# Three changes to a DLRM tower on eight cores: spreads ahead of the layer 2 steps, the parts of x0 laid out by row, 20 of 24 units on VectorE

## The chip, the cores and the metric

The kernel runs on the 8 cores of one Trainium2 chip. The batch of 1024 samples is split, 128 samples a core; the cores exchange nothing. The metric is the device time in microseconds of the slowest core, the median over the runs.

## What is computed

```python
e = stack([tbl_f[ids[:, f]] for f in range(24)], axis=1)     # (1024, 24, 16), float32
X0 = Xk = e                                                   # batch, features, 16 dims
for W in (W0, W1, W2):                                        # 64 outputs each
    Wr = W.reshape(24, H_prev, 64)                            # H_prev = 24, 64, 64
    Xk = einsum('bfd,bhd,fho->bod', X0, Xk, Wr)
    outs.append(Xk.sum(axis=2))
z = concatenate(outs, axis=1)                                 # (1024, 192)
h = relu(concatenate([z, dense_ctx], axis=1) @ W_top1 + b_top1)
h = relu(h @ W_top2 + b_top2)
y = h @ W_top3
```

Each of the three layers multiplies every feature of x0 with every row of the layer before, dimension by dimension, and sums the products with weights.

## The kernel before

It is written by hand, one instruction stream for each engine, with semaphores between them. Within an engine everything runs in the written order, so a wait holds up all that stands behind it. "c" is one of two halves of the core's samples, "u" one of two chunks of a half: 32 samples x 16 dimensions = 512 columns, a bank of PSUM.

**The head.** GpSimd gathers 24 features in six quads of four. VectorE splits each quad (`split`, L583 to L589) into three bfloat16 parts whose sum is the float32 value and writes them to `embedded_parts`, in which one partition is a sample. `transpose_parts` (L339) brings them into rows: for each of the 16 dimensions d a matmul has the 96 part-rows of d as its weights and one to three copies of the identity as its moving operand, four d to a bank. ScalarE and VectorE (`copy_parts`, L594) cast the four banks to `x0_parts`. TensorE then forms layer 1 out of spreads and squares (L351, L361, L603, L370) and ScalarE copies its result, x1, to `x1_twice`, 64 rows written twice. `keep_warm` (L329) fills gaps of TensorE with matmuls whose result nobody reads.

**Layer 2.** Its 24 features are 12 tiles of two, taken in six pairs q of tiles for each half c. A unit is (c, q, u). For each unit TensorE spreads the two tiles (two matmuls of 512 columns, L380, from 32 partitions each), so that every feature stands in 64 rows; the spread is multiplied with `x1_twice`; and `layer2(c, q, a)` multiplies tile a of both units of a pair with its weights and adds to `x2_ps` (L415, two matmuls, each of which the profile records as two).

- VectorE's units: `spread_for_dve` writes one of two slots of `spread_ps` and waits until the product two before is made; `product` (L612) reads the slot from PSUM and writes one of 8 places of `products`.
- GpSimd can't be given PSUM here: `spread_for_pool` writes `x1_ps`, ScalarE copies it to `pool_spread`, and GpSimd multiplies that (L291) into one of 4 places of `pool_products`. The next spread for GpSimd waits for that copy.
- `POOL_PAIRS` are the pairs of GpSimd, `PAIR_ORDER` is the order of pairs in each half. With (4, 5) GpSimd has 8 units and VectorE 16.

GpSimd's own order is: the block-diagonal x0 of half 0 (L281), its products of half 0, the sums z1 of half 0 (L307), the block of half 1, its products and sums of half 1.

**Layer 3.** When a half of x2 is complete, ScalarE copies it, `transpose_groups` (L424), `interact` (L437, L438) and `sum_z3` (L449) follow; those of half 0 stand between the layer 2 steps of half 1. The tail is layer 3 of half 1 and the three matrices of the tower (L553 to L568).

Of the kernel before, what the change touches and what calls it, by code (L numbers as in the profile page):

```python
# [27 lines left out]
BF16 = mybir.dt.bfloat16  # L28
# [5 lines left out]
P = 128  # L34
BATCH, FEATURES, DIM, HIDDEN = 1024, 24, 16, 64
SAMPLES = BATCH // CORES
QUAD = 4
# [9 lines left out]
PARTS = 3  # L47
# [20 lines left out]
POOL_PAIRS = (4, 5)  # L68
PAIR_ORDER = ((0, 1, 2, 3, 4, 5), (0, 4, 1, 2, 5, 3))
# [18 lines left out]
def dlrm_cin_tower(nc, ids, tables, w0, w0_mirror, w1, w2, top1, top1_bias, top2, top2_bias, top3,  # L88
                   dense_t, identity, select_g, select_f, select_h, sum_h, same_sample, out):
    with ExitStack() as ctx:  # L90
        def sb(name, shape, dtype=F32):
            return ctx.enter_context(nc.sbuf_tensor(name, shape, dtype))
# [13 lines left out]
        embedded_parts = sb("embedded_parts", [P, QUAD_PAIRS, PAIR_ROWS, DIM], BF16)  # L106
# [158 lines left out]
        def _(pool):  # L265
# [46 lines left out]
            product(0, 4, 0)  # L312
            product(0, 4, 1)
# [4 lines left out]
            product(1, 4, 0)  # L318
            product(1, 4, 1)
# [5 lines left out]
        def _(pe):  # L325
# [6 lines left out]
            def transpose_parts():  # L332
# [3 lines left out]
                for d in range(DIM):  # L336
# [3 lines left out]
                                          embedded_parts[:, :, :, d].rearrange("p j r -> p (j r)"),  # L340
# [145 lines left out]
            pe.wait_ge(w1_loaded, 16 * 2 * NJ)  # L486
            layer2(0, 0, 0)
            spread_for_dve(0, 1, 0)
            layer2(0, 0, 1)
            spread_for_dve(0, 1, 1)  # L490
            spread_for_pool(0)
            layer2(0, 1, 0)
            spread_for_dve(0, 2, 0)
            spread_for_pool(1)
            layer2(0, 1, 1)
            spread_for_dve(0, 2, 1)
            spread_for_pool(2)
            layer2(0, 2, 0)
            spread_for_dve(0, 3, 0)
            spread_for_pool(3)  # L500
            layer2(0, 2, 1)
            spread_for_dve(0, 3, 1)
            spread_for_pool(4)
            layer2(0, 3, 0)
            spread_for_dve(1, 0, 0)
            spread_for_pool(5)
            layer2(0, 3, 1)
            spread_for_dve(1, 0, 1)
            spread_for_pool(6)
            layer2(0, 4, 0)  # L510
            spread_for_dve(1, 1, 0)
            spread_for_pool(7)
            layer2(0, 4, 1)
            spread_for_dve(1, 1, 1)
            layer2(0, 5, 0)
            layer2(0, 5, 1)
            layer2(1, 0, 0)
            spread_for_dve(1, 2, 0)
# [3 lines left out]
            transpose_groups(0, 1)  # L522
            spread_for_dve(1, 2, 1)
            layer2(1, 4, 0)
            layer2(1, 4, 1)
# [3 lines left out]
            layer2(1, 1, 0)  # L529
            spread_for_dve(1, 3, 0)  # L530
            interact(1, range(CHUNK_G))
            layer2(1, 1, 1)
# [3 lines left out]
            sum_z3(0)  # L536
            layer2(1, 5, 0)
            layer2(1, 5, 1)
            layer2(1, 3, 0)
            layer2(1, 3, 1)  # L540

# [302 lines left out]
```

## Time and profile before

| | |
|---|---|
| runs | 104.87, 106.16, 106.55 us; median 106.16 |
| profiled execution | 106.11 us, of which the span of the slowest core is 104.3 |
| spans of the 8 cores | 102.3 to 104.3 us |
| busy: TensorE 65%, its weight loads 27% | 67.7 and 28.5 us |
| busy: GpSimd 51%, VectorE 37%, ScalarE 30% | 53.6, 38.6 and 31.2 us |

The span is from the first to the last instruction on the slowest core; the time also has what lies around it, here 1.8 us. In the names of the profile digits are left out: `x_ps` is any of `x1_ps` and `x2_ps`, and `z_tree` is `z1_tree`. Matmul ends are modelled, so the distance from one start to the next tells more than a matmul's length.

### The profile page before, as it was taken

The page shows a single profiled execution, that of the slowest core. Times are in us where ns is not written, and L with a number is a line of the kernel's source. Part 1 is how long each engine was busy: PE and PEld are TensorE (multiplying, and loading weights), DVE is VectorE, ACT ScalarE, POOL GpSimd, SP SyncE. Part 2 cuts the span into 40 slices and gives each one's busy share as a digit, 9 for nine tenths or more (in the row PEclk, how much of TensorE's full clock was granted, in tenths as well). Part 3 has the DMA queues.
Part 4 walks back from the last instruction along what each step waited for, and adds up shares of the span by engine and source line. Part 5 has one row for each costly group of instructions (what it writes and reads, how often), then busy time and mean ns, then how long its engine had stood idle before and what let it go on. Part 6 is the DMA issues. An engine that isn't in the chain of part 4 may idle for free.

```text
span 104.3 us, 1083 instructions; the slowest of 8 cores (102.3 to 104.3 us)
## 1 busy us (share of the span) xinstructions
PE 67.7 (65%) x398; PEld 28.5 (27%) x399; DVE 38.6 (37%) x71; ACT 31.2 (30%) x59; POOL 53.6 (51%) x47
## 2 busy tenths in 40 slices
PE   0000000000699699999959595699997999977992
PEld 0000000000244484222201111112223446616980
DVE  0028313303030344676754554847745062011021
ACT  4000101101010147566771333735232220044031
POOL 0878777777776002700000189999999993000000
PEclk9999999999999999999985999999999999999999
DMA  1799960000000242000000000000000000000000
GB/s 26 182 238 234 251 126 7 6 6 6 6 8 8 76 47 28 0 6 3 0 0 0 0 0 0 0 0 0 0 0 0 6 0 0 3 3 0 6 0 0
DMA packets 5704, 3.35 MB, mean 32 GB/s; under 512 B 3425, under 2 KB 5234, under 8 KB 5698
## 3 DMA queue, kind: packets, MB, share of 16 engines
q1 hardware_dynamic: 4928, 3.08, 12.3%
q0 software_dynamic: 768, 0.20, 2.6%
q8 instruction: 3, 0.05, 0.2%
q14 instruction: 3, 0.02, 0.1%
q10 hardware_dynamic: 2, 0.00, 0.0%
HBM read 3.08 MB, written 0.20 MB: 31 GB/s over the span
## 4 chain that ended last, share of the span: by engine, by line
POOL 37%; PE 32%; issue 20%; DMA 4%; ACT 4%; DVE 1%; POOLq 0%; DVEq 0%
POOL embedded L268 22%; POOL pool_products L291 11%; PE x_ps L415 9%; PE spread_ps L339 3%; PE x_ps L370 3%; PE x_ps L449 3%; PE x_ps L351 2%; PE spread_ps L361 2%; POOL z_tree L307 2%; DMA embedded<-in_tbl,ids_sb 2%; POOL block_x L281 2%; DMA ids_sb<-in_ids 2%; PE x_ps L329 1%; ACT squares L666 1%; ACT x_twice L666 1%
## 5 line engine op out<-in xcount | busy, mean ns | idle before, releaser
L268 POOL DMA_INDIRECT embedded<-in_tbl,ids_sb x24 | 23.4, 975 | 9.2 <-issue 7.0
L329 PE MATMUL x_ps<-select_tile,ident_bf 128*128 128x512 bf16 x34 | 9.5, 432 | 27.0 <-DMA embedded<-in_tbl,ids_sb 27.0
L291 POOL TENSOR_TENSOR pool_products<-pool_spread,x_twice 128x1024 f32<-128x1024 f32 x8 | 18.7, 2356 | 16.1 <-ACT pool_spread L666 16.1
L612 DVE TENSOR_TENSOR products<-spread_ps,x_twice 128x1024 f32<-128x1024 f32 x16 | 19.5, 1224 | 16.0 <-PE spread_ps L380 16.0
L415 PE MATMUL x_ps<-products,w_sb 128*64 128x512 f32 x64 | 18.2, 653 | 4.4 <-DVE products L612 4.4
L329 PEld LDWEIGHTS x_ps<-select_tile,ident_bf 128*128 128x128 bf16 x35 | 3.7, 110 | 31.8 <-issue 28.9
L666 ACT ACTIVATE pool_spread<-x_ps 128x1024 f32<-128x1024 f32 x8 | 8.2, 1024 | 10.4 <-PE x_ps L380 10.4
L281 POOL TENSOR_TENSOR block_x<-grouped_x,mask 128x1536 f32<-128x1536 f32 x2 | 5.7, 2840 | 7.6 <-DMA grouped_x<-x_groups 7.6
L666 ACT ACTIVATE embedded_df<-embedded 128x64 f32<-128x64 f32 x6 | 2.2, 360 | 24.2 <-DMA embedded<-in_tbl,ids_sb 24.2
L603 DVE TENSOR_TENSOR squares<-squares,spread_ps 112x1024 f32<-112x1024 f32 (+2 forms) x6 | 7.3, 1220 | 4.5 <-PE spread_ps L361 3.1
L415 PE MATMUL x_ps<-pool_products,w_sb 128*64 128x512 f32 x32 | 8.1, 606 | 0.7 <-POOL pool_products L291 0.7
L583 DVE CAST embedded_parts<-embedded 128x64 bf16<-128x64 f32 x6 | 1.2, 201 | 19.4 <-DMA embedded<-in_tbl,ids_sb 19.4
L666 ACT ACTIVATE squares<-x_ps 112x512 f32<-112x512 f32 (+2 forms) x12 | 6.5, 593 | 4.3 <-PE x_ps L351 4.3
L415 PEld LDWEIGHTS x_ps<-products,w_sb 128*64 128x64 f32 x64 | 4.3, 140 | 10.4 <-issue 5.0
L370 PE MATMUL x_ps<-squares,w_sb 112*64 112x512 f32 (+2 forms) x24 | 6.5, 618 | 0.0
L380 PE MATMUL spread_ps<-x_parts,select_tile 32*128 32x512 bf16 x32 | 6.4, 398 | 0.0
L666 ACT ACTIVATE x_twice<-x_ps 64x512 f32<-64x512 f32 x8 | 4.7, 591 | 1.3 <-PE x_ps L370 1.1
L380 PEld LDWEIGHTS spread_ps<-x_parts,select_tile 32*128 32x128 bf16 x32 | 1.5, 91 | 13.2 <-issue 10.7
L380 PE MATMUL x_ps<-x_parts,select_tile 32*128 32x512 bf16 x16 | 4.1, 379 | 0.0
L666 ACT ACTIVATE z<-x_ps 64x32 f32<-64x32 f32 (+2 forms) x5 | 1.0, 200 | 10.2 <-PE x_ps L449 5.6
L666 ACT ACTIVATE x<-x_ps 128x256 f32<-128x256 f32 x4 | 2.1, 613 | 5.5 <-PE x_ps L415 5.5
L351 PE MATMUL x_ps<-x_parts,select_left 96*128 96x512 bf16 x12 | 3.6, 380 | 0.0
(73 smaller groups left out, 73.0 us busy)
## 6 DMA issues: line engine op xcount, KB each, us to landing
top_sb<-in_top SPq DMA_DIRECT2D x1, 512.0 KB, 5.0
w_sb<-in_w SPq DMA_DIRECT2D x5, 96.0 KB, 4.0
select_f_sb<-in_select_f SPq DMA_DIRECT2D x1, 448.0 KB, 4.2
embedded<-in_tbl,ids_sb POOLq DMA_INDIRECT x24, 2.4
w_sb<-in_w SPq DMA_DIRECT2D x1, 384.0 KB, 4.3
top_z<-in_top SPq DMA_DIRECT2D x1, 256.0 KB, 4.7
select_g_sb<-in_select_g SPq DMA_DIRECT2D x1, 192.0 KB, 5.0
x_groups<-embedded_df SPq DMA_DIRECT2D x1, 192.0 KB, 1.9
```

What stands on the lines that cost most here:

```text
L268: nc.gpsimd.indirect_dma_start(out=embedded[:, f, :], out_offset=None, in_=tables[f], in_offset=bass.IndirectOffsetOnAxis(ap=ids_sb[:, f:f ...
L281: nc.gpsimd.tensor_tensor(block_x0[:, g, 1:, :], grouped_x0[:, g, :].unsqueeze(3).broadcast_to(shape), mask[:].unsqueeze(1).unsqueeze(1).b ...
L291: nc.gpsimd.tensor_tensor(pool_products[:, n % POOL_RING], pool_spread[:, n], x1_twice[:, c, u].unsqueeze(1).broadcast_to([P, 2, BANK]), A ...
L329: nc.tensor.matmul(x1_ps[:, 0], ident_bf16[:, 0], select_tile[:].rearrange("p f h -> p (f h)")[:, 0:BANK], start=True, stop=True)
L339: mm = nc.tensor.matmul(parts_banks[0:X0_ROWS, bank, n * P:(n + copies) * P], embedded_parts[:, :, :, d].rearrange("p j r -> p (j r)"), id ...
L351: nc.tensor.matmul(left_banks[n % 2], select_left[0:X0_ROWS, g, :], x0_parts[0:X0_ROWS, k * BANK:(k + 1) * BANK], start=True, stop=True).t ...
L370: mm = nc.tensor.matmul(x1_ps[u * HIDDEN:(u + 1) * HIDDEN, c, :], w0_sb[0:rows, g, :], squares[0:rows, g, (2 * c + u) * BANK:(2 * c + u + ...
L380: mm = nc.tensor.matmul(to[:, a, :], select_tile[rows, 2 * t:2 * t + 2, :].rearrange("p f h -> p (f h)"), x0_parts[rows, k * BANK:(k + 1) ...
L415: mm = nc.tensor.matmul(x2_ps[u * HIDDEN:(u + 1) * HIDDEN, c, :], w1_sb[:, t % 2, t // 2, :], of_q[:, a, :], start=(q == order[0] and a == ...
L603: nc.vector.tensor_tensor(at, at, spread_ps[rows, n % 2].rearrange("p u n -> p (u n)"), ALU.mult).then_inc(squares_made, 1)
L612: nc.vector.tensor_tensor(products[:, n % RING], slot_of(c, q, u), x1_twice[:, c, u].unsqueeze(1).broadcast_to([P, 2, BANK]), ALU.mult).th ...
L666: return nc.scalar.activation(dst, src, ACT.Copy)
```

## The change

1. `embedded_parts` is laid out as dimension, then row, instead of row, then dimension. The 96 weights of one transposing matmul now lie side by side, and VectorE's splits and the clearing of the pads write with a stride.
2. In layer 2, both spreads of VectorE's next pair stand ahead of the two `layer2` steps of the current pair; before, one spread stood behind each step.
3. `POOL_PAIRS` is (5,): GpSimd multiplies 4 units, VectorE 20. The pairs are reordered, and where layer 3 of half 0 stands between them moves with them.

```diff
-POOL_PAIRS = (4, 5)
-PAIR_ORDER = ((0, 1, 2, 3, 4, 5), (0, 4, 1, 2, 5, 3))
+POOL_PAIRS = (5,)
+PAIR_ORDER = ((0, 1, 2, 5, 3, 4), (0, 1, 5, 2, 3, 4))
...
-        embedded_parts = sb("embedded_parts", [P, QUAD_PAIRS, PAIR_ROWS, DIM], BF16)
+        embedded_parts = sb("embedded_parts", [P, DIM, QUAD_PAIRS, PAIR_ROWS], BF16)
...
-                                          embedded_parts[:, :, :, d].rearrange("p j r -> p (j r)"),
+                                          embedded_parts[:, d].rearrange("p j r -> p (j r)"),
...
+            spread_for_dve(0, 1, 0)
             layer2(0, 0, 0)
-            spread_for_dve(0, 1, 0)
+            spread_for_dve(0, 1, 1)
             layer2(0, 0, 1)
-            spread_for_dve(0, 1, 1)
             spread_for_pool(0)
+            spread_for_dve(0, 2, 0)
+            spread_for_dve(0, 2, 1)
             layer2(0, 1, 0)
-            spread_for_dve(0, 2, 0)
             spread_for_pool(1)
             layer2(0, 1, 1)
-            spread_for_dve(0, 2, 1)
             spread_for_pool(2)
...
             layer2(1, 0, 0)
-            spread_for_dve(1, 2, 0)
             layer2(1, 0, 1)
             pe.wait_ge(spread_copied, len(POOL_UNITS))
             transpose_groups(0, 0)
             transpose_groups(0, 1)
+            spread_for_dve(1, 2, 0)
             spread_for_dve(1, 2, 1)
-            layer2(1, 4, 0)
-            layer2(1, 4, 1)
+            layer2(1, 1, 0)
+            layer2(1, 1, 1)
...
-                parts = [embedded_parts[:, i // 2, first + QUAD * t:first + QUAD * (t + 1), :] for t in range(PARTS)]
+                parts = [embedded_parts[:, :, i // 2, first + QUAD * t:first + QUAD * (t + 1)].rearrange("p d f -> p f d")
+                         for t in range(PARTS)]
...
-            nc.vector.memset(embedded_parts[:, :, 2 * PART_ROWS:, :], 0.0).then_inc(pads_cleared, 1)
+            nc.vector.memset(embedded_parts[:, :, :, 2 * PART_ROWS:], 0.0).then_inc(pads_cleared, 1)
```

TensorE from the last step of layer 1 on, before. `x_parts,select_tile` into `spread_ps` is a spread for VectorE, into `x_ps` one for GpSimd; `products,w_sb` is a step of layer 2.

```order
L370 MATMUL x_ps<-squares,w_sb 64x512 x2
L415 MATMUL x_ps<-products,w_sb 64x512 x2
L380 MATMUL spread_ps<-x_parts,select_tile 128x512 x2
L415 MATMUL x_ps<-products,w_sb 64x512 x2
L380 MATMUL spread_ps<-x_parts,select_tile 128x512 x2
L380 MATMUL x_ps<-x_parts,select_tile 128x512 x2
L415 MATMUL x_ps<-products,w_sb 64x512 x2
L380 MATMUL spread_ps<-x_parts,select_tile 128x512 x2
L380 MATMUL x_ps<-x_parts,select_tile 128x512 x2
L415 MATMUL x_ps<-products,w_sb 64x512 x2
```

The same place after the change, where the lines of the code are four lower in number:

```order
L366 MATMUL x_ps<-squares,w_sb 64x512 x2
L376 MATMUL spread_ps<-x_parts,select_tile 128x512 x2
L411 MATMUL x_ps<-products,w_sb 64x512 x2
L376 MATMUL spread_ps<-x_parts,select_tile 128x512 x2
L411 MATMUL x_ps<-products,w_sb 64x512 x2
L376 MATMUL x_ps<-x_parts,select_tile 128x512 x2
L376 MATMUL spread_ps<-x_parts,select_tile 128x512 x4
L411 MATMUL x_ps<-products,w_sb 64x512 x2
L376 MATMUL x_ps<-x_parts,select_tile 128x512 x2
L411 MATMUL x_ps<-products,w_sb 64x512 x2
```

A spread now stands ahead of the first step of layer 2, and from the second pair on two spreads stand together ahead of the steps. A spread for GpSimd no longer stands beside one for VectorE at each step.

TensorE at the end of half 0 and the beginning of half 1, before:

```order
L380 MATMUL x_ps<-x_parts,select_tile 128x512 x2
L415 MATMUL x_ps<-pool_products,w_sb 64x512 x2
L380 MATMUL spread_ps<-x_parts,select_tile 128x512 x2
L415 MATMUL x_ps<-pool_products,w_sb 64x512 x4
L415 MATMUL x_ps<-products,w_sb 64x512 x2
L380 MATMUL spread_ps<-x_parts,select_tile 128x512 x2
L415 MATMUL x_ps<-products,w_sb 64x512 x2
L424 MATMUL x_ps<-ident,x 128x128 x4
```

And after the change, from the second step of the third pair on:

```order
L411 MATMUL x_ps<-products,w_sb 64x512 x2
L411 MATMUL x_ps<-pool_products,w_sb 64x512 x4
L376 MATMUL spread_ps<-x_parts,select_tile 128x512 x4
L411 MATMUL x_ps<-products,w_sb 64x512 x4
L376 MATMUL spread_ps<-x_parts,select_tile 128x512 x4
L411 MATMUL x_ps<-products,w_sb 64x512 x4
L376 MATMUL spread_ps<-x_parts,select_tile 128x512 x4
L411 MATMUL x_ps<-products,w_sb 64x512 x4
L420 MATMUL x_ps<-ident,x 128x128 x4
```

GpSimd's pair (0, 5) is now the fourth of six, right behind the third, and the spreads of VectorE's next pair (0, 4) stand behind its two steps. On GpSimd the two groups of four products (L291) become two groups of two; the rest of its order is as it was.

## Rows read from the trace of the kernel before

**Rows 1.** The list of cores: span and mean granted TensorE clock.

```profile
core 1: 102.8 us, clock 1.000
...
core 5: 104.3 us, clock 0.984
```

**Rows 2.** Windows of core 5: length, busy PE, PEld, DVE, ACT, POOL, granted clock, DMA.

```profile
52.50:55.00 2.50, 1.41 (x6) 0.23 (x4) 1.15 (x2) 2.18 (x4) 0.00 (x0) 0.82 0.00 0
55.00:57.50 2.50, 2.50 (x8) 0.40 (x6) 1.22 (x1) 0.19 (x1) 0.00 (x0) 0.50 0.00 0
```

**Rows 3.** The page's chain that ended last (core 5): shares of the span.

```profile
POOL 37%; PE 32%; issue 20%; DMA 4%; ACT 4%; DVE 1%; POOLq 0%; DVEq 0%
POOL embedded L268 22%; POOL pool_products L291 11%; PE x_ps L415 9%; PE spread_ps L339 3%; PE x_ps L370 3%; PE x_ps L449 3%; PE x_ps L351 2%; PE spread_ps L361 2%; POOL z_tree L307 2%; DMA embedded<-in_tbl,ids_sb 2%; POOL block_x L281 2%; DMA ids_sb<-in_ids 2%; PE x_ps L329 1%; ACT squares L666 1%; ACT x_twice L666 1%
```

**Rows 4.** Timeline of core 0, the head: start, length, engine, instruction [idle before].

```profile
34.44 0.20 DVE L583 CAST embedded_parts<-embedded 128x64 bf16<-128x64 f32 x1 [4.09 <-DMA embedded<-in_tbl,ids_sb]
...
35.53 3.06 PE L339 MATMUL spread_ps<-ident_bf,embedded_parts 128*96 128x384 bf16 x16 [0.83 <-DVE embedded_parts L589]
...
38.63 0.75 DVE L594 CAST x_parts<-spread_ps 96x256 bf16<-96x256 f32 x2 [0.75 <-PE spread_ps L339]
```

**Rows 5.** Instructions of core 5 that read or write two tiles: duration ns min/median/max.

```profile
L339 PEld LDWEIGHTS spread_ps<-ident_bf,embedded_parts x16: 253/276/278, 34.9 to 37.6; 128*96 128x96 bf16 x16
...
L351 PEld LDWEIGHTS x_ps<-x_parts,select_left x5: 95/95/96, 39.2 to 41.6; 96*128 96x128 bf16 x5
```

**Rows 6.** Groups by line and shape, core 5: busy us, mean ns | idle before.

```profile
L666 ACT ACTIVATE x<-x_ps 128x256 f32<-128x256 f32 x4 | 2.1, 619 | 5.5 <-PE x_ps L415 5.5
...
L666 ACT ACTIVATE grouped_x<-x_ps 128x256 f32<-128x256 f32 x2 | 0.7, 382 | 1.7 <-PE x_ps L424 1.7
```

**Rows 7.** Timeline of core 1, the start of layer 2.

```profile
51.35 2.36 DVE L612 TENSOR_TENSOR products<-spread_ps,x_twice 128x1024 f32<-128x1024 f32 x2
...
53.85 1.08 PE L415 MATMUL x_ps<-products,w_sb 128*64 128x512 f32 x4 [1.10 <-DVE products L612]
```

**Rows 8.** Timeline of core 1, the regular stretch of layer 2 and two later places.

```profile
58.91 0.39 PE L380 MATMUL spread_ps<-x_parts,select_tile 32*128 32x512 bf16 x2
...
59.34 1.22 DVE L612 TENSOR_TENSOR products<-spread_ps,x_twice 128x1024 f32<-128x1024 f32 x1 [1.50 <-PE spread_ps L380]
...
59.45 1.08 PE L415 MATMUL x_ps<-products,w_sb 128*64 128x512 f32 x4
...
60.89 1.22 DVE L612 TENSOR_TENSOR products<-spread_ps,x_twice 128x1024 f32<-128x1024 f32 x1 [0.32 <-PE spread_ps L380]
61.10 1.02 ACT L666 ACTIVATE pool_spread<-x_ps 128x1024 f32<-128x1024 f32 x1 [0.52 <-PE x_ps L380]
...
62.17 1.08 PE L415 MATMUL x_ps<-products,w_sb 128*64 128x512 f32 x4 [1.11 <-DVE products L612]
...
63.18 0.39 PE L380 MATMUL spread_ps<-x_parts,select_tile 32*128 32x512 bf16 x2
...
76.46 0.66 PE L424 MATMUL x_ps<-ident,x 128*128 128x128 f32 x4
...
78.08 1.94 PE L415 MATMUL x_ps<-pool_products,w_sb 128*64 128x512 f32 x8 [0.65 <-POOL pool_products L291]
```

**Rows 9.** The chain that ended last on core 1: start, length, what.

```profile
80.73 0.86 PE x_ps L415 x4
81.59 0.32 PE spread_ps L380 x2
...
85.81 1.22 PE x_ps L449 x21
...
90.68 0.61 ACT x L666
```

**Rows 10.** Timeline of core 1, GpSimd's products.

```profile
60.66 7.00 POOL L291 TENSOR_TENSOR pool_products<-pool_spread,x_twice 128x1024 f32<-128x1024 f32 x3 [0.36 <-ACT pool_spread L666]
...
73.35 9.32 POOL L291 TENSOR_TENSOR pool_products<-pool_spread,x_twice 128x1024 f32<-128x1024 f32 x4
```

More of the change, by code:

```diff
@@ L311, in _ @@
             block_diagonal(0)
-            product(0, 4, 0)
-            product(0, 4, 1)
             product(0, 5, 0)
@@ L317, in _ @@
             block_diagonal(1)
-            product(1, 4, 0)
-            product(1, 4, 1)
             product(1, 5, 0)
@@ L486, in _ @@
             pe.wait_ge(w1_loaded, 16 * 2 * NJ)
+            spread_for_dve(0, 1, 0)
             layer2(0, 0, 0)
-            spread_for_dve(0, 1, 0)
+            spread_for_dve(0, 1, 1)
             layer2(0, 0, 1)
-            spread_for_dve(0, 1, 1)
             spread_for_pool(0)
+            spread_for_dve(0, 2, 0)
+            spread_for_dve(0, 2, 1)
             layer2(0, 1, 0)
-            spread_for_dve(0, 2, 0)
             spread_for_pool(1)
             layer2(0, 1, 1)
-            spread_for_dve(0, 2, 1)
             spread_for_pool(2)
+            spread_for_dve(0, 3, 0)
+            spread_for_dve(0, 3, 1)
             layer2(0, 2, 0)
-            spread_for_dve(0, 3, 0)
             spread_for_pool(3)
             layer2(0, 2, 1)
[L502 to L514, printed above, removed]
             layer2(0, 5, 0)
             layer2(0, 5, 1)
+            spread_for_dve(0, 4, 0)
+            spread_for_dve(0, 4, 1)
+            layer2(0, 3, 0)
+            layer2(0, 3, 1)
+            spread_for_dve(1, 0, 0)
+            spread_for_dve(1, 0, 1)
+            layer2(0, 4, 0)
+            layer2(0, 4, 1)
+            spread_for_dve(1, 1, 0)
+            spread_for_dve(1, 1, 1)
             layer2(1, 0, 0)
-            spread_for_dve(1, 2, 0)
             layer2(1, 0, 1)
@@ L528, in _ @@
             interact(0, range(CHUNK_G))
-            layer2(1, 1, 0)
+            layer2(1, 5, 0)
+            layer2(1, 5, 1)
             spread_for_dve(1, 3, 0)
-            interact(1, range(CHUNK_G))
-            layer2(1, 1, 1)
             spread_for_dve(1, 3, 1)
@@ L535, in _ @@
             layer2(1, 2, 1)
-            sum_z3(0)
-            layer2(1, 5, 0)
-            layer2(1, 5, 1)
+            interact(1, range(CHUNK_G))
+            spread_for_dve(1, 4, 0)
+            spread_for_dve(1, 4, 1)
             layer2(1, 3, 0)
             layer2(1, 3, 1)
+            sum_z3(0)
+            layer2(1, 4, 0)
+            layer2(1, 4, 1)
             transpose_groups(1, 0)
```

## The prediction, made before the changed kernel was run

> **What bounds the kernel now.** First the list of cores: the slowest span is 104.3 us, that of core 1 is 102.8 [rows 1], and five more are like core 1. The windows of core 5 give the difference: between 52.5 and 57.5 us TensorE had the lower of its two levels (1.2 GHz instead of 2.4, granted clock 0.50 in the second half of this stretch); it fell just after the engine had sat idle from 52.7 to 53.8 [rows 2, 7]. One other core reads the same; the rest idle there too and keep 1.00. That costs 104.3 - 102.8 = 1.5 us. The profiled execution took 106.11 us, 1.8 above its span and 0.05 under the median of 106.16, so I work against 106.11 and do the sums on core 1, whose clock is undisturbed.
>
> Then the chain that ended last: GpSimd has 37% of the span, of which 11% are its products (L291) and 22% the gathers [rows 3]. The timeline shows why. Layer 2 needs, for each tile pair, two spreads (TensorE), two products (VectorE or GpSimd), two layer2 steps (TensorE). In the regular stretch TensorE runs spread (58.91), layer2 (59.45), the second spread, then stands 1.11 us until VectorE has finished the product begun at 60.89, and the next layer2 starts at 62.17, the next spread 1.01 later [rows 8]: from 58.91 to 63.18 a VectorE pair costs 4.27 us, while its two products are only 2.44 us of work. Later GpSimd ends last: its second four products run from 73.35 to 82.67 [rows 10], TensorE waits 0.65 us for one at 78.08 [rows 8] and the rest of layer 2 is ordered around them. Layer 2 runs from 53.85 to the copy of x2 at 90.68 [rows 7, 9], 36.8 us.
>
> **Part 1, the layout of the parts.** In the head the 16 transposing matmuls take 3.06 us [rows 4] for 4608 columns. In layer 2 the 4096 columns of two steps, each record 512, take 1.94 us with the end of the last (eight records, rows 8), about 0.215 a record; so 4608 columns are worth 1.94 us; what sets the pace is the weight load, 276 ns for 96 columns out of a layout in which neighbours are 32 bytes apart, against 95 ns for 128 columns that lie side by side [rows 5]. The change makes them neighbours. I take 2.1 us (1.94, plus a little at each of the four 128-column matmuls whose 0.054 us can't cover a load): 0.96 us off. Everything after hangs on the last bank: the casts start 0.04 us behind it, at 38.63 [rows 4], and the first spread of layer 1 needs them, while the earlier banks' casts lie beside the transposes still to come. So it counts in full.
>
> The price is on VectorE: the splits now write, and read again, at a stride of 192 bytes. No row shows VectorE at such a stride. Bounds: nothing (VectorE's ops here are 0.20 us of mostly fixed cost), or what ScalarE pays for a scattered write, 619 against 382 ns for 256 elements, 0.93 ns an element [rows 6]: 0.06 us for 64 elements, at three writes and two reads of the last quad 0.3 us. Of six quads only the last counts; VectorE had idled 4.09 us for its gather [rows 4]. I take 0.1, nearer to nothing since 64 elements are few: net 0.86, between 0.66 and 0.96. The memset of the pads moves to scattered writes too, at the very start, under the wait for the first loads.
>
> On scattered reads, the Trainium skill (SBUF — State Buffer, "Door 1: The DMA port swizzle") says that every access which crosses into a new 16-byte line pays a penalty. The weight loads agree with it: 276 against 95 ns [rows 5]. By the same sentence VectorE's writes get dearer here, since each element now has a line of its own; were that as dear as ScalarE's scattered write, the net would be 0.66 and the sum 101.2 instead of 101.0.
>
> **Part 2, both spreads ahead of the layer2 steps.** VectorE's slots are two, and a spread waits only for the product two before it. Rules from the rows: a product takes 1.22 us and the next can start 1.27 after the one before; a product starts 0.43 after its spread [58.91 to 59.34, rows 8]; TensorE resumes 0.06 after a product (60.89 + 1.22 to 62.17); a layer2 step is 0.88 ahead of another one (eight records span 1.94, of which some 0.17 are the pipelined end that the next matmul doesn't wait for: rows 8), and 1.01 ahead of a spread (62.17 to 63.18); a spread ahead of layer2 is 0.32 [rows 9], two together 0.54 (58.91 to 59.45, there one for VectorE and one for GpSimd, rows 8). A new pair then needs of TensorE 0.54 + 0.88 + 1.01 = 2.43 us and of VectorE 2 x 1.27 = 2.54. While TensorE does the layer2 steps of a pair, VectorE multiplies the next. The period is 2.54, VectorE's, instead of 4.27.
>
> **Part 3, four units move from GpSimd to VectorE.** VectorE has 20 products, GpSimd 4, so ScalarE copies 4 spreads less, 4 x 1.02 us [rows 8] that were off the path. On VectorE the move adds 4 x 1.22 = 4.9 us, on the path; it is paid by part 2. Walking the new order on core 1's old clock, starts in us: first layer2 at 53.85 as before (its wait for product 2, ended 53.71, stays; the first spread now stands ahead of it and the 1.1 us of idle become 0.75). Pair 1's layer2 at 56.9, pair 2's at 60.1: three spreads for GpSimd stand in between, one alone each time (0.32), and the third waits 0.2 us for ScalarE's copy. Then GpSimd's pair (0,5): its products begin at 57.95 as before (60.66 less the idle of 0.36 and a product of 2.35) and are 2.33 each (7.00 for three, rows 10), ready at 62.6; TensorE is there at 62.4 and goes on at 62.7. Here VectorE starves: the spreads of pair 4 stand behind these two steps and start at 64.6, its products end at 67.5, 2.5 us of idle. Layer2 of pair 3 65.1, of pair 4 67.9, of (1,0) 70.4; four transposes of x2 at 72.3 (0.6 us, rows 8; x2 was copied by 71); (1,1) 73.4; interact 0.7 us (78.08 + 1.94 to 80.73, rows 8, 9); (1,5) 75.9; (1,2) 78.3 with 2.4 us of VectorE idle ahead of (1,3); interact 80.1; (1,3) 81.4; sum_z3 at 83.1 (1.3 us: 1.22 for 21 of its 24 records, rows 9); (1,4) 84.4, done 86.2, and the copy of x2 at 86.4. Before it is at 90.68: 4.27 us less.
>
> GpSimd is off the path in the second half: after 62.6 it needs the same 5.7 us for z1 and the block (67.66 to 73.35, rows 10), then two products, 73.0, wanted at 75.9. Nothing else issues more: the matmuls, the DMAs and the tail after 90.68 are the same, and the tail moves as a whole.
>
> **Sum.** 106.11 - 4.27 - 0.86 = 101.0 us, if the lower clock again hits one core at the start of layer 2 and costs the same 1.5 us. That part is TensorE's in both kernels.
>
> **Rivals.**
> 1. The lower clock stays away: 99.5 us. For it: the idle ahead of layer 2 shrinks from 1.1 to 0.75 us, and later TensorE hardly stops. Against it: before, idle of 1.11 us every 4.27 never lowered it, so what lowered it at 53.9 isn't the idle alone, and the rest of that stretch is unchanged. Two of eight cores had it, and of the three timed runs 104.87 fits one without, 106.16 and 106.55 with it.
> 2. The head gives nothing, because the casts after it or VectorE's scattered splits take the gain back: 101.9. Against it speaks that the last casts start 0.04 us after the last transpose.
> 3. The clock falls twice, or falls where TensorE has no slack: one more time 1.5 us, 102.5.
> 4. Slower than before: VectorE and TensorE don't overlap as planned, so that the period of a pair stays at 4.27 us and there are now ten pairs. From 53.85 nine periods are 38.4, the last layer2 pair and the copy 2.0: 94.3 instead of 90.68; less the head, 108.9 us. It decides from a period of (4.27 + 0.86) / 9 + 2.54 = 3.1 us on. For it: every product would have to wait for the layer2 steps of the pair before. Against it: the two slots of spread_ps, and products back to back, 2.36 us for two, at 51.35 [rows 7].
> 5. GpSimd stays the bound, which would mean that its products come late at (0,5) and hold up VectorE's spreads behind it: each microsecond late is one lost, with 0.3 already in the sum; ready at 63.6, it gives 102.0.
>
> **Chances.** Forecast 0.45, rival 1 0.34, rivals 2 and 5 0.10, rival 3 0.08, rival 4 0.03. The range from 98.8 to 102.7 takes in rival 1 with the cheapest head (99.4) and 0.6 us below it for the roundings of the walk, and rivals 2, 3 and 5 as priced; it leaves out the mixtures of them and rival 4. A measurement here tells about 2% (2.1 us) from no change. Faster by more than that (under 104.0): 0.95; within: 0.03; slower: 0.02.
>
> **What the profile after would show.** Step 1: weight loads of the transposes near 100 ns and their stretch about 2.1 us; the last quad's four VectorE ops 0.1 us longer than now. Step 2: VectorE's products 1.27 apart in most of layer 2, period near 2.5, TensorE waits for products under 0.1 us. Step 3: VectorE idle some 2.5 us ahead of pairs (0,4) and (1,3), GpSimd's last product by 73 less the head, layer 2 about 32.5 us long. Wrong would be: a TensorE wait of 0.5 us and more for GpSimd at (0,5), products slower than 1.22 us while GpSimd works, two adjacent VectorE spreads that cost more than 0.54 us (up to 0.75 if they don't overlap, some 1 to 2 us over ten pairs, partly hidden), or a granted clock under 1.00 after 60 us.

## The result, and the profile after

The changed kernel takes 100.13 us (median of 4 runs, 99.83 to 100.71) and the kernel before, on the same chip, 106.25 (4 runs): ratio 0.947, 95% interval 0.938 to 0.955. A second batch of the same changed kernel gave 99.86 (6 runs, 99.73 to 99.94), ratio 0.946 [0.941, 0.951]. The forecast was 101.0, the range 98.8 to 102.7. Medians here are of all executions, ratios and intervals of the fast ones alone, which leaves out those over 1.5% above the fastest of their kernel and those with one die behind the other at a lower clock.

The list of cores after (the slowest was 104.3, [rows 1]), and the windows of core 5 at the place of [rows 2]; its columns are the same:

```profile
core 1: 98.0 us, clock 1.000
core 2: 98.8 us, clock 1.000
core 7: 97.0 us, clock 1.000
```

```profile
52.50:55.00 2.50, 1.85 (x11) 0.49 (x10) 2.13 (x3) 2.07 (x4) 0.00 (x0) 1.00 0.00 0
55.00:57.50 2.50, 2.50 (x16) 0.50 (x12) 2.19 (x3) 1.02 (x1) 0.47 (x1) 1.00 0.00 0
```

No core lost the clock: where core 5 had 0.82 and 0.50 it now has 1.00. The slowest core is now core 2, for another reason: its last quad comes late, so that its split begins at 35.86 us and not at 34.13 as on core 1. In the second batch's profile no core is so late, and the longest span is 98.0. The page after, busy times and the chain that ended last:

```profile
PE 65.9 (67%) x398; PEld 27.1 (27%) x399; DVE 46.4 (47%) x75; ACT 27.1 (27%) x55; POOL 44.7 (45%) x43
...
PE 52%; issue 18%; DVE 13%; DMA 9%; POOL 3%; ACT 3%; DVEq 0%
...
L609 DVE TENSOR_TENSOR products<-spread_ps,x_twice 128x1024 f32<-128x1024 f32 x20 | 23.6, 1220 | 8.1 <-PE spread_ps L376 8.0
L411 PE MATMUL x_ps<-products,w_sb 128*64 128x512 f32 x80 | 20.2, 608 | 0.6 <-DVE products L609 0.6
```

The chain was 37% GpSimd and 32% TensorE [rows 3]; now TensorE has 52%, GpSimd 3%, and none of GpSimd's products is in it. (How much of the gathers the chain takes in changes with the core: in the second batch's profile they are 17%, still without a product of GpSimd's.) VectorE's 20 products keep their 1.22 us, and the layer 2 steps wait for them once, 0.6 us in all.

**The head**, core 1 after: the last quad's four VectorE operations, the transposes with their weight loads, the casts, and layer 1.

```profile
34.13 0.33 DVE L580 CAST embedded_parts<-embedded 128x64 bf16<-128x64 f32 x1 [3.28 <-DMA embedded<-in_tbl,ids_sb]
...
35.15 0.48 DVE L586 TENSOR_TENSOR embedded_parts<-embedded_rest,embedded_parts 128x64 bf16<-128x64 f32 x1
35.74 1.96 PEld L335 LDWEIGHTS spread_ps<-ident_bf,embedded_parts 128*96 128x96 bf16 x16 [1.07 <-issue]
35.77 2.13 PE L335 MATMUL spread_ps<-ident_bf,embedded_parts 128*96 128x384 bf16 x16 [0.60 <-issue]
...
38.12 1.35 DVE L591 CAST x_parts<-spread_ps 96x512 bf16<-96x512 f32 x3 [2.50 <-PE spread_ps L335]
...
39.29 0.59 PE L347 MATMUL x_ps<-x_parts,select_left 96*128 96x512 bf16 x2 [0.60 <-DVE x_parts L591]
```

The weight loads take 123 ns each (1.96 for 16) instead of 276 [rows 5], the transposes 2.13 us instead of 3.06 [rows 4]. But the split of the last quad lasts from 34.13 to 35.63, 1.50 us; on core 0 before it was 34.44 to 35.38, 0.94 [rows 4]. On most cores the first cast of the last quad and the first spread of layer 1 lie 4.39 us apart instead of 4.75.

**Layer 2**, TensorE on core 1 after (before: [rows 7 to 9]):

```profile
53.80 1.08 PE L411 MATMUL x_ps<-products,w_sb 128*64 128x512 f32 x4 [0.65 <-DVE products L609]
...
57.90 0.39 PE L376 MATMUL x_ps<-x_parts,select_tile 32*128 32x512 bf16 x2
58.22 1.08 PE L411 MATMUL x_ps<-products,w_sb 128*64 128x512 f32 x4
...
60.16 1.08 PE L411 MATMUL x_ps<-products,w_sb 128*64 128x512 f32 x4
...
61.48 1.08 PE L411 MATMUL x_ps<-products,w_sb 128*64 128x512 f32 x4
62.42 1.94 PE L411 MATMUL x_ps<-pool_products,w_sb 128*64 128x512 f32 x8
64.29 0.60 PE L376 MATMUL spread_ps<-x_parts,select_tile 32*128 32x512 bf16 x4
64.83 1.94 PE L411 MATMUL x_ps<-products,w_sb 128*64 128x512 f32 x8
66.70 0.83 PE L376 MATMUL spread_ps<-x_parts,select_tile 32*128 32x512 bf16 x4
67.45 1.94 PE L411 MATMUL x_ps<-products,w_sb 128*64 128x512 f32 x8
...
69.86 1.94 PE L411 MATMUL x_ps<-products,w_sb 128*64 128x512 f32 x8
```

VectorE, GpSimd and ScalarE on the same core:

```profile
64.72 4.76 DVE L609 TENSOR_TENSOR products<-spread_ps,x_twice 128x1024 f32<-128x1024 f32 x4 [2.32 <-PE spread_ps L376]
```

```profile
57.67 4.70 POOL L291 TENSOR_TENSOR pool_products<-pool_spread,x_twice 128x1024 f32<-128x1024 f32 x2 [14.49 <-ACT pool_spread L663]
```

```profile
85.88 1.03 ACT L663 ACTIVATE x<-x_ps 128x256 f32<-128x256 f32 x2 [1.50 <-PE x_ps L411]
```

The chain that ended last on core 1, where the second spread of a pair waits for its slot:

```profile
65.86 1.23 DVE products L609
...
67.14 0.39 PE spread_ps L376 x2
```

From the first layer2 step at 53.80 on TensorE hardly stops, and a pair of VectorE's takes 2.41 to 2.62 us (64.83, 67.45, 69.86 on the next pair), or 3.28 where one spread for GpSimd stands alone between its steps and another ahead of the next pair (56.88 to 60.16), instead of 4.27. GpSimd's pair is ready at 62.37, TensorE comes at 62.42 and doesn't wait. From the first layer2 step to the copy of x2 it is 85.88 - 53.80 = 32.08 us; before, 90.68 - 53.85 = 36.83 [rows 7, 9]: 4.75 less.

### The profile page after: what moved, and what is told of

It is laid out like the page before. It is cut to its first block, busy times and chain, and to the rows that moved or that the text cites. A ratio compares the mean times of both kernels' runs of the same rounds, so it can differ in the third digit from the quotient of the medians.

```text
span 98.8 us, 1079 instructions; the slowest of 8 cores (97.0 to 98.8 us)
## 1 busy us (share of the span) xinstructions
PE 65.9 (67%) x398; PEld 27.1 (27%) x399; DVE 46.4 (47%) x75; ACT 27.1 (27%) x55; POOL 44.7 (45%) x43
## 4 chain that ended last, share of the span: by engine, by line
PE 52%; issue 18%; DVE 13%; DMA 9%; POOL 3%; ACT 3%; DVEq 0%
PE x_ps L411 20%; DMA embedded<-in_tbl,ids_sb 6%; PE x_ps L366 5%; PE spread_ps L376 4%; POOL embedded L268 3%; PE spread_ps L357 3%; PE x_ps L445 3%; DVE embedded_parts L586 3%; DVE products L609 3%; PE x_ps L347 3%; DVE embedded_parts L584 3%; DMA ids_sb<-in_ids 3%; PE spread_ps L335 2%; DVE embedded_parts L580 2%; DVE embedded_rest L582 2%
## 5 line engine op out<-in xcount | busy, mean ns | idle before, releaser
L325 PE MATMUL x_ps<-select_tile,ident_bf 128*128 128x512 bf16 x34 | 10.7, 476 | 28.4 <-DMA embedded<-in_tbl,ids_sb 28.3
L609 DVE TENSOR_TENSOR products<-spread_ps,x_twice 128x1024 f32<-128x1024 f32 x20 | 23.6, 1220 | 8.1 <-PE spread_ps L376 8.0
L411 PE MATMUL x_ps<-products,w_sb 128*64 128x512 f32 x80 | 20.2, 608 | 0.6 <-DVE products L609 0.6
L291 POOL TENSOR_TENSOR pool_products<-pool_spread,x_twice 128x1024 f32<-128x1024 f32 x4 | 9.4, 2358 | 14.6 <-ACT pool_spread L663 14.6
L580 DVE CAST embedded_parts<-embedded 128x64 bf16<-128x64 f32 x6 | 2.0, 338 | 16.2 <-DMA embedded<-in_tbl,ids_sb 16.2
L411 PEld LDWEIGHTS x_ps<-products,w_sb 128*64 128x64 f32 x80 | 5.0, 135 | 8.2 <-issue 6.3
L663 ACT ACTIVATE pool_spread<-x_ps 128x1024 f32<-128x1024 f32 x4 | 4.1, 1024 | 3.2 <-PE x_ps L376 3.2
L615 DVE CAST ident_bf<-ident 128x384 bf16<-128x384 f32 x1 | 0.6, 553 | 7.5 <-DMA select_g_sb<-in_select_g 7.5
L411 PE MATMUL x_ps<-pool_products,w_sb 128*64 128x512 f32 x16 | 3.9, 598 | 0.0
L357 PE MATMUL spread_ps<-x_parts,select_partner 96*128 96x512 bf16 x12 | 3.6, 382 | 0.0
```

What stands on the lines that cost most here:

```text
L291: nc.gpsimd.tensor_tensor(pool_products[:, n % POOL_RING], pool_spread[:, n], x1_twice[:, c, u].unsqueeze(1).broadcast_to([P, 2, BANK]), A ...
L325: nc.tensor.matmul(x1_ps[:, 0], ident_bf16[:, 0], select_tile[:].rearrange("p f h -> p (f h)")[:, 0:BANK], start=True, stop=True)
L357: mm = nc.tensor.matmul(spread_ps[:, n % 2, u, :], select_partner[0:X0_ROWS, g, :], x0_parts[0:X0_ROWS, k * BANK:(k + 1) * BANK], start=Tr ...
L411: mm = nc.tensor.matmul(x2_ps[u * HIDDEN:(u + 1) * HIDDEN, c, :], w1_sb[:, t % 2, t // 2, :], of_q[:, a, :], start=(q == order[0] and a == ...
L609: nc.vector.tensor_tensor(products[:, n % RING], slot_of(c, q, u), x1_twice[:, c, u].unsqueeze(1).broadcast_to([P, 2, BANK]), ALU.mult).th ...
L663: return nc.scalar.activation(dst, src, ACT.Copy)
```

## The experiments

Runs with the same "before" beside them give its clock as well: over the four batches of experiments the lower level hit 64 of 448 cores' executions (56 runs of eight cores), one in seven, with at least one such core in 43 of the 56 runs. The median span of such a core is 104.2 us, that of the others 102.7. The time, which goes by the slowest core, has a median of 106.15 us in the 43 runs and of 105.02 in the other 13.

### The three parts one by one

The first takes the new layout back out of the changed kernel.

```diff
-        embedded_parts = sb("embedded_parts", [P, DIM, QUAD_PAIRS, PAIR_ROWS], BF16)
+        embedded_parts = sb("embedded_parts", [P, QUAD_PAIRS, PAIR_ROWS, DIM], BF16)
```

> The changed kernel with the old layout of embedded_parts and the old clearing and splitting; the order of layer 2 and the 20 units of VectorE stay. Theory (from the trace of the changed kernel: transposes 2.13 instead of 3.06 us, the last quad's split 1.50 instead of 0.94 us): the layout is worth 0.93 - 0.56 = 0.37 us, so 100.5 us against 100.13, and the trace shows 3.06 and 0.94 again. Rival (the forecast's price, the split only 0.1 us dearer): 0.86 us, 101.0. Rival (the gain is hidden by the keep-warm matmuls or the casts): 100.1.

Measured: 100.04 us (6 runs, 99.88 to 100.17), ratio 0.946 [0.941, 0.951]; the two batches of the changed kernel were 100.13 and 99.86. Transposes and split are at 3.06 and 0.94 us again and the distance at 4.75; still the time doesn't move measurably. The layout's gain isn't in the result.

The second leaves the layout and the share of GpSimd as before and only puts both spreads ahead.

```diff
+            spread_for_dve(0, 1, 0)
             layer2(0, 0, 0)
-            spread_for_dve(0, 1, 0)
+            spread_for_dve(0, 1, 1)
             layer2(0, 0, 1)
-            spread_for_dve(0, 1, 1)
```

> The kernel before with part 2 alone: both spreads of VectorE's next pair ahead of the two layer2 steps; GpSimd keeps 8 units, layout and order of pairs as before. Theory (GpSimd's chain is the bound then: products of half 0 from 57.7 to 67.1, 5.7 us for z1 and block, four more products to 82.1, and TensorE waits for (1,4) at about 77.5 with some 12 us of work behind it): the copy of x2 at about 89.9 instead of 90.7, the whole 105.4 us, or 103.9 if the lower clock stays away. Rival (the order of the spreads gives the gain by itself): 102 or less, VectorE's period of 2.5 us setting the end.

Measured: 106.4 us (10 runs), ratio 1.007 [1.003, 1.011]: 0.7% longer than before, not shorter. TensorE now arrives early at a pair of GpSimd's, which still makes eight products. Core 2, undisturbed, TensorE and GpSimd:

```profile
77.30 1.94 PE L415 MATMUL x_ps<-pool_products,w_sb 128*64 128x512 f32 x8 [3.60 <-POOL pool_products L291]
```

```profile
72.61 9.27 POOL L291 TENSOR_TENSOR pool_products<-pool_spread,x_twice 128x1024 f32<-128x1024 f32 x4
```

And core 1 of the same execution, windows with the columns of [rows 2]:

```profile
74.00:77.00 3.00, 0.18 (x2) 0.18 (x4) 0.00 (x0) 0.00 (x0) 3.00 (x3) 0.82 0.00 0
77.00:80.00 3.00, 3.00 (x8) 0.83 (x9) 0.00 (x0) 0.00 (x0) 3.00 (x2) 0.50 0.03 5
```

Around TensorE's wait of 3.6 us for GpSimd the clock falls: in this execution on seven of the eight cores, and on none at the start of layer 2, where the idle is 0.65 us here. In all, 74 of 80 cores' executions lost it. A core without the fall has 101.6 us, 1.1 less than before; the fall takes more than that back. So part 2 alone turns VectorE's wait into one for GpSimd and buys the lower clock with it.

The third has part 3, and the new layout, and leaves one spread behind each step. Against the changed kernel it begins as follows and goes on in the same way through layer 2:

```diff
-            spread_for_dve(0, 1, 0)
             layer2(0, 0, 0)
-            spread_for_dve(0, 1, 1)
+            spread_for_dve(0, 1, 0)
             layer2(0, 0, 1)
+            spread_for_dve(0, 1, 1)
```

> The changed kernel without part 2: GpSimd has 4 units, the layout is the new one, but one spread stands behind each layer2 step as before. Theory (VectorE's pair still costs 4.27 us and there are ten of them): layer 2 lasts up to 40 us instead of 36.8, the whole 107.5 to 109.5 us, slower than before; GpSimd idle for most of it. Rival (the move alone relieves the bound, and the order of the spreads only adds): 103 or less.

Measured: 112.48 us (4 runs), ratio 1.062 [1.054, 1.071]. The products of one pair and the next (core 2, VectorE):

```profile
59.15 1.22 DVE L609 TENSOR_TENSOR products<-spread_ps,x_twice 128x1024 f32<-128x1024 f32 x1 [1.50 <-PE spread_ps L376]
60.69 1.22 DVE L609 TENSOR_TENSOR products<-spread_ps,x_twice 128x1024 f32<-128x1024 f32 x1 [0.32 <-PE spread_ps L376]
63.41 1.22 DVE L609 TENSOR_TENSOR products<-spread_ps,x_twice 128x1024 f32<-128x1024 f32 x1 [1.50 <-PE spread_ps L376]
```

Here the period is 4.26 again. Over the whole stretch it is 4.1 to 5.1, longest where GpSimd's pair or interact stands between, and 4.5 on the average of seven (59.15 to 90.59): this is rival 4 made real, and dearer than its 4.27. The expectation was too low for two reasons: these longer periods, and the clock, which 12 of 32 cores' executions lost (in the profiled execution the undisturbed cores had 107.8 to 109.0). Parts 2 and 3 are worth nothing or less than nothing alone, +0.7% and +6.2%, and together -5.4% (the run with the old layout).

At the other end, GpSimd multiplies nothing and VectorE all 24 units:

```diff
-POOL_PAIRS = (5,)
-PAIR_ORDER = ((0, 1, 2, 5, 3, 4), (0, 1, 5, 2, 3, 4))
+POOL_PAIRS = ()
+PAIR_ORDER = ((0, 1, 2, 3, 4, 5), (0, 1, 2, 3, 4, 5))
```

> All 24 units on VectorE, none on GpSimd, both spreads always ahead; no spreads for GpSimd and no copies of them. Theory (after the change TensorE is the bound of layer 2): four spreads and their stops less, 1.5 us, two more pairs of spreads for VectorE, 1.3 us: the same as the changed kernel within 0.5 us. Rival (VectorE bounds layer 2): 24 products at 1.27 and the stretch of layer 2 longer by 1 us and more, 101.2. Rival (GpSimd's part still costs): 99 or less.

Measured: 100.27 us (4 runs, 100.20 to 100.33), ratio 0.950 [0.943, 0.957]. It is 0.4 us more than the changed kernel of the same batch, so GpSimd's four units are worth little. Between the pairs TensorE has no idle with this share either (core 7), but a pair takes 2.46 to 2.57 us where TensorE's own work is 2.41, since the second spread waits for its slot: VectorE is close behind.

### The lower clock

Two experiments on the idle of TensorE ahead of layer 2, 1.10 us before and 0.65 after. One puts it back into the changed kernel:

```diff
-            spread_for_dve(0, 1, 0)
             layer2(0, 0, 0)
+            spread_for_dve(0, 1, 0)
             spread_for_dve(0, 1, 1)
```

> The changed kernel, only spread (0,1,0) is behind the first layer2 step again, so that TensorE idles 1.1 us ahead of it instead of 0.7. Timing theory: VectorE's product 2 starts 1.4 us later, TensorE waits 1.2 us for it at pair 1, 101.3 us if the clock stays up. Clock theory (it is the length of the idle ahead of layer 2 that lets the clock fall): some of the 8 cores show a granted clock under 1.000 again in most executions, and those are at 102.8. Rival (it was something else in the stretch, or chance): all cores at 1.000 in all executions, 101.3.

Measured: 101.76 us (6 runs, 101.06 to 103.61), ratio 0.960 [0.955, 0.966]. By the medians that is 1.9 us above the changed kernel, by the ratios 1.5. In every execution at least one core lost the clock (8 of 48); core 7, windows as [rows 2]:

```profile
52.50:55.00 2.50, 1.40 (x6) 0.25 (x4) 1.33 (x2) 2.00 (x4) 0.00 (x0) 0.82 0.00 0
55.00:57.50 2.50, 2.50 (x9) 0.43 (x8) 1.05 (x1) 0.36 (x1) 0.00 (x0) 0.50 0.00 0
```

That is the picture of core 5 before. The undisturbed cores are 1.2 us longer (98.8 against 97.6), which the order itself costs; only the rest, 0.3 to 0.7 us, is the clock's. The other fills the idle of the kernel before with matmuls that nobody reads:

```diff
+            for _ in range(4):
+                nc.tensor.matmul(x2_ps[:, 1], ident_bf16[:, 0], ...)
             layer2(0, 0, 0)
```

> The kernel before with four matmuls more, whose result nobody reads, in TensorE's idle of 1.1 us ahead of the first layer2 step (they write the bank of x2 that half 1 begins afresh later). Theory (the idle lets the clock fall on one core in eight, and the slowest core is then 1.5 us late): no core falls any more, 104.7 us instead of 105.8 to 106.2, everything else as before. Rival (the fall comes from something else): cores still fall and the time stays.

Measured: 104.81 us (12 runs), none of 96 cores' executions with the lower clock; in the same batch the kernel before had 22 of 136 and 105.95 us. That is 1.1 us less by the medians; the ratio, 0.995 [0.991, 0.999], gives only about 0.5, since some of the runs with a fallen core don't count in it.

Together: with the 1.10 us of idle the clock fell in 64 of 448 (before), 12 of 32 (one spread behind each step) and 8 of 48 cores' executions, with the idle filled in none of 96. With 0.65 us it fell in none of 344: changed kernel, old layout, all on VectorE, and below the narrower splits, the grouped order, both, and the delayed transfers. The run with more matmuls ahead of the transposes, below, also has 0.65 us, and 5 of its 48 cores' executions lost the clock; the one of them that has a trace lost it in the head, at 38 us, and not here. A fall on some core is the usual case before. It costs that core 1.5 us and the time, by the medians of 106.15 and 105.02, 1.1: that is part of the change's gain.

### The head's gain

In the splits of the changed kernel the innermost loop runs over the 16 dimensions, so every write of 2 bytes goes 192 bytes on. Here it runs over the four features, whose places lie side by side; the reads of `embedded` are strided in exchange.

```diff
-                whole = embedded[:, QUAD * i:QUAD * (i + 1), :]
+                whole = embedded[:, QUAD * i:QUAD * (i + 1), :].rearrange("p f d -> p d f")
...
-                parts = [embedded_parts[:, :, i // 2, ...].rearrange("p d f -> p f d") for t in range(PARTS)]
+                parts = [embedded_parts[:, :, i // 2, ...] for t in range(PARTS)]
```

> The changed kernel, but VectorE's splits go through a quad dimension by dimension with the four features inside, so that they write runs of four neighbours (8 bytes) and read the gathered values at a stride of 64 bytes. Theory (the scattered two-byte writes make the last quad's split 1.50 us instead of 0.94): about 1.1 us, 0.4 us less in all, 99.7. Rival (scattered reads cost as much as scattered writes): 1.5 us and no gain.

Measured: 99.84 us (6 runs), ratio 0.946 [0.941, 0.951], the same as the changed kernel, though the split is short again. First and last operation of the last quad, core 2:

```profile
34.29 0.21 DVE L579 CAST embedded_parts<-embedded 128x64 bf16<-128x64 f32 x1 [3.58 <-DMA embedded<-in_tbl,ids_sb]
...
35.06 0.22 DVE L585 TENSOR_TENSOR embedded_parts<-embedded_rest,embedded_parts 128x64 bf16<-128x64 f32 x1
```

0.99 us instead of 1.50, and 3.88 us instead of 4.39 up to layer 1: the price was the scattered writes. The two operations that read `embedded`, now at a stride of 64 bytes, take 0.21 and 0.26 us, against 0.20 and 0.23 in the kernel before. (The Trainium skill, SBUF — State Buffer, "Door 1: The DMA port swizzle", says that an access pays for each new 16-byte line. For VectorE's writes the trace agrees, with four writes to a line 0.22, with one 0.48; for its reads, each in a line of its own, the price is only 0.01 to 0.03 us for 64 elements.) The list of cores shows where the gain stays:

```profile
core 2: 96.8 us, clock 1.000
...
core 5: 98.0 us, clock 1.000
core 6: 97.9 us, clock 1.000
core 7: 98.0 us, clock 1.000
```

Most cores win, the slowest don't. What holds cores 5 and 7 back is seen on core 7 of the changed kernel's second batch, TensorE and the casts:

```profile
35.66 2.08 PE L335 MATMUL spread_ps<-ident_bf,embedded_parts 128*96 128x384 bf16 x15 [0.55 <-issue]
37.89 0.22 PE L335 MATMUL spread_ps<-ident_bf,embedded_parts 128*96 128x128 bf16 x1 [0.15 <-issue]
...
38.10 1.08 ACT L663 ACTIVATE x_parts<-spread_ps 96x512 bf16<-96x512 f32 x2 [3.74 <-PE spread_ps L335]
38.16 1.35 DVE L591 CAST x_parts<-spread_ps 96x512 bf16<-96x512 f32 x3 [2.65 <-PE spread_ps L335]
...
39.33 0.59 PE L347 MATMUL x_ps<-x_parts,select_left 96*128 96x512 bf16 x2 [0.58 <-DVE x_parts L591]
```

All four banks' casts begin behind the last transpose instead of one by one. On most such cores TensorE's stream also stops ("issue") ahead of the sixteenth transpose or behind it, for 0.15 us here and up to 0.95 elsewhere; core 1 above shows no such stop there, and its casts come late all the same. Layer 1 starts at 39.1 to 39.4 us on such a core, in the kernel before (39.20, 39.38) as with every layout. In each profile it is two cores of one die, 1 and 3 or 5 and 7. Core 6 in the list had only a late gather (its last one issued at 33.9 us, others 32.3 to 33.3). Two attempts at the cause follow. The first, on top of the narrower splits, puts eight matmuls more, with their weight loads, ahead of the transposes:

```diff
-            keep_warm(WARM_UP)
+            keep_warm(WARM_UP - 8)
+            keep_warm(16, BANK // 2)
```

> The changed kernel with the splits with the four features inside, and the last 8 of the 28 warm-up matmuls of TensorE cut into 16 of 256 columns: the same columns and time, 8 matmuls and 8 weight loads more in TensorE's stream ahead of the transposes. Nothing is left out. Question: why on two of the eight cores all casts of the four banks start only behind the last transpose. Theory (TensorE's instruction stream stalls at a fixed place of the program there, which delays its signals): with 16 more instructions the place moves, the distance from the last quad's first cast to layer 1 is 3.9 us on all eight cores, and the time goes from 99.84 to about 99.1 us. Rival (it belongs to those cores and to the moment, not to the place in the program): two cores still have 5.2 us and more, and the time stays at 99.8.

Measured: 100.67 us (6 runs, 100.00 to 105.25), ratio 0.948 [0.942, 0.953]. Two cores stop as before, 1 and 3, but at another place. Core 1, TensorE:

```profile
35.67 1.09 PE L335 MATMUL spread_ps<-ident_bf,embedded_parts 128*96 128x384 bf16 x7
37.82 1.21 PE L335 MATMUL spread_ps<-ident_bf,embedded_parts 128*96 128x128 bf16 x9 [1.06 <-issue]
```

The stop now begins behind the seventh transpose and not behind the fifteenth, on core 3 too: eight matmuls earlier, just as many as were put ahead. It still ends at 37.8 to 37.9 us. So the theory was right that the stop keeps to a place in TensorE's stream of instructions, and wrong that moving it would help: now nine transposes are left behind it on core 1 instead of one. On core 3 it is longer, and there the clock falls as well; windows as [rows 2]:

```profile
36.00:38.00 2.00, 0.28 (x2) 0.07 (x2) 0.00 (x0) 0.00 (x0) 0.00 (x0) 1.00 0.62 79
38.00:40.00 2.00, 2.00 (x9) 1.46 (x10) 0.73 (x2) 1.19 (x2) 1.06 (x1) 0.54 0.15 19
```

The last experiment delays two transfers (x0 written by sample and read back in groups) that fill the DMA engines at that moment; its base is the last kernel of the next section, with the grouped order and the narrower splits.

```diff
             sp.wait_ge(x0_permuted, QUADS)
+            sp.wait_ge(parts_transposed, DIM // PARTS_D)
```

> The kernel with the grouped order and the splits with the four features inside, in which the write of x0 by sample and its reading back as groups (two transfers on SyncE's queue) wait until the last transposing matmul is done. Nothing is left out. Question: why on two of the eight cores the transposes stop for 0.4 to 2 us and all casts start behind the last of them. Theory (TensorE's instructions come late there because those two transfers fill the DMA engines, whose share reaches 1.0 at 37 to 38 us): the stops on those two cores go, the distance from the last quad's first cast to layer 1 is 3.9 us on all eight cores, the slowest span goes from 97.1 to about 96.3 us, and the time from 98.83 to 98.1; the grouping lands 3 us later, which GpSimd has to spare. Rival (the transfers have nothing to do with it): two cores of one die still stop, and the time stays at 98.8. Second rival (it moves the stop into layer 1, where TensorE has no slack either): 98.8 to 100.

Measured: 98.86 us (6 runs), ratio 0.938 [0.932, 0.944], against 98.83 and 0.933 for its base, on another chip; cores 5 and 7 still have 5.3 and 5.1 us to layer 1, the others 3.9 to 4.4. These transfers don't explain the late casts. What is shown is that the stop keeps to a place in the stream of instructions and ends near 37.8 us; what TensorE waits for there, and why on two cores of one die, stays open.

### A faster version

In the changed kernel two of the spreads for GpSimd in half 0 stand alone between two steps (57.90, 61.17), and the one between them starts 0.2 us late, at 59.41, behind ScalarE's copy. A step with such a spread behind it costs 1.34 us to the next step (56.88 to 58.22), two steps without one 1.87 for both (62.42 to 64.29). Here they stand beside VectorE's spreads, and pair (0, 5) comes one place later:

```diff
-PAIR_ORDER = ((0, 1, 2, 5, 3, 4), (0, 1, 5, 2, 3, 4))
+PAIR_ORDER = ((0, 1, 2, 3, 5, 4), (0, 1, 5, 2, 3, 4))
...
             layer2(0, 1, 0)
-            spread_for_pool(1)
             layer2(0, 1, 1)
-            spread_for_pool(2)
+            spread_for_pool(1)
             spread_for_dve(0, 3, 0)
```

(The second piece shows one of three such moves.)

> The changed kernel with the three single spreads for GpSimd of half 0 put directly beside the pairs of spreads for VectorE, and GpSimd's pair (0, 5) one place later. Nothing is left out. Theory (layer 2 is bound by TensorE's own instructions now, and a spread that stands alone between two steps costs about 0.2 us more than one beside others): layer 2 gets 0.5 to 0.6 us shorter, 99.3 us. Rival (VectorE or GpSimd sets the end, so that the order of TensorE doesn't matter): the same 99.9 as the changed kernel. Second rival: GpSimd's third copy now comes too late for its pair and TensorE waits there: 100.5 or more.

Measured: 98.88 us (5 runs, 98.69 to 98.95), ratio 0.933 [0.929, 0.938]. With the narrower splits added:

> The grouped order and the splits with the four features inside, together. Nothing is left out. Theory: the two parts add on each core, but the two cores whose first spread of layer 1 starts at 39.3 us with every layout set the time, so that the time is that of the grouped order alone, 99.3 us, while the other six cores are 0.5 us shorter than with the grouped order alone. Rival (the head's gain shows in the time once layer 2 is shorter): 98.8.

Measured: 98.83 us (6 runs, 98.57 to 98.91), ratio 0.933 [0.929, 0.937]: a percent faster than the change itself. TensorE on core 0 in the regular stretch:

```profile
56.17 1.94 PE L411 MATMUL x_ps<-products,w_sb 128*64 128x512 f32 x8
58.04 0.39 PE L376 MATMUL x_ps<-x_parts,select_tile 32*128 32x512 bf16 x2
58.05 0.82 PE L376 MATMUL spread_ps<-x_parts,select_tile 32*128 32x512 bf16 x4
58.79 1.94 PE L411 MATMUL x_ps<-products,w_sb 128*64 128x512 f32 x8
```

The pair takes 2.62 us (56.17 to 58.79) with one spread for GpSimd in it; it took 3.28 with two, one of them alone. Layer 2 takes 31.1 us instead of 32.1. The forecast for the grouped order, 99.3, was 0.4 too high: the three moved spreads were worth more than 0.2 us each, 1.0 together. The narrower splits again shorten cores (the fastest 95.0 us) but not the slowest, 97.1.

## Why the prediction was right, and where it was not

- **The bound.** Right: a pair costs TensorE and VectorE in turn before, and GpSimd ends last. Undoing each part shows it: part 2 without part 3 only reaches GpSimd's wait (3.60 us), part 3 without part 2 has periods of 4.1 to 5.1 us.
- **Layer 2, forecast -4.27, measured -4.75.** The walk's milestones held to 0.1 us up to (0, 5): pair 1 at 56.88 (56.9), pair 2 at 60.16 (60.1), GpSimd's pair at 62.42 (62.4). That was ready at 62.37 (62.6), so 0.3 us of waiting for GpSimd didn't come, and pair 3 is at 64.83 (65.1). The other mis-sized term is the period. TensorE's 2.43 was right: two spreads and two steps take 2.41 (67.45 to 69.86). VectorE's 2 x 1.27 = 2.54, which the forecast took as the longer, was too long: two products whose spreads are both there start 1.14 apart (64.72 and 65.86; the 2.36 for two at 51.35 before [rows 7] already showed that), and only the next one starts 1.27 later, at 67.13. So TensorE and VectorE tie at 2.41, and it is 2.62 where the second spread waits for its slot (67.14). Pair 4 is at 67.45 (67.9), (1, 0) at 69.86 (70.4), and the 0.5 us stay up to the copy of x2.
- **The idle ahead of layer 2.** Forecast 0.75, measured 0.65.
- **Step "the price is on VectorE", missed.** Forecast 0.1 with a bound of 0.3, measured 1.50 - 0.94 = 0.56 us. ScalarE's scattered write at 0.93 ns an element was no upper bound for VectorE's: the cast went from 0.20 to 0.33 and the subtraction that writes there from 0.23 to 0.48 us, 2 to 4 ns an element. The transposes came out as forecast, -0.93 against -0.96.
- **"So it counts in full", missed.** A net of 0.37 us remained on six cores, and nothing in the time, since two others begin layer 1 at a moment that no layout moved. That everything after hangs on the last bank alone held for the six only. The forecast read the head from core 0 and the rest from core 1; the list of distances over all eight cores would have shown in the trace before that three of them aren't like core 0: 5.32 and 5.68 us on cores 5 and 7, whose casts come late, and 5.25 on core 1, where the transposes begin late, at 35.74.
- **The clock, missed.** The sum assumed that it falls again; rival 1 had 0.34. It fell in none of the 80 cores' executions of the changed kernel, and the two experiments show what decides: with 1.10 us of idle there it falls now and then, with 0.65 it doesn't. The argument against rival 1, that the same idle in the regular stretch never lowered it, was about another place and kept its weight wrongly.
- **The sum.** 106.11 - 1.5 (clock) - 4.75 (layer 2) - 0 (head) = 99.86, what the second batch measured; the first measured 100.13. That it fits to the last digit is chance, as these are the terms of single profiles: by the medians of many runs the clock is worth 1.1 us and the rest 5.2 (105.02 to 99.86). That the forecast, 101.0, lies so near is luck in part: the head's 0.86 too much stands against the clock's 1.5 and layer 2's 0.48 too little. What came is rivals 1 and 2 together, a mixture that the range didn't set out to cover; with the forecast's own terms it gives 106.11 - 1.5 - 4.27 = 100.3. The mechanism of layer 2, the largest term, was forecast rightly.

## What to carry to other kernels

Two steps in the order of work that only pay together must be costed together and alone: the first moves the wait to the next engine, and here bought a lower TensorE clock with it. A gain in a stage counts only if the slowest core has it, so read the stage's length on every core before adding it up. And where a layout is turned for one engine's reads, let the writer's innermost loop run over neighbours.

## What the hardware showed that was not expected

- TensorE's granted clock fell from 1.00 to 0.50 behind an idle of 1.10 us, on one core in seven, and behind 0.65 us at the same place in none of 344 cores' executions; four unread matmuls (1.04 us) in the gap were worth 1.1 us by the medians, 0.5 by the ratio.
- VectorE's write of 64 bfloat16 elements at 192 bytes took 0.33 us as a cast and 0.48 us as a subtraction, against 0.20 and 0.23 side by side; in runs of four it took 0.21 and 0.22. Reading float32 at a stride of 64 bytes cost it 0.01 to 0.03 us for 64 elements.
- A spread alone between two layer 2 steps costs 0.46 us (1.34 from step to step, less the 0.88 of a step), one beside VectorE's two at most 0.21 (58.04 to 58.79 is 0.75 for three spreads, 64.29 to 64.83 is 0.54 for two).
- In each profile two cores of one die take longer than the others from the last quad's first cast to layer 1, mostly by 0.5 to 1.7 us and mostly with a short stop of TensorE's stream. With eight matmuls more ahead of the transposes the stop came eight matmuls earlier, behind the seventh transpose instead of the fifteenth, and still ended at 37.8 to 37.9 us.
